# Moving a layer normalisation in the cross-attention loop ahead of a reciprocal, with GpSimd held until it is done

### What does this kernel compute?

```python
x = x + attn(layernorm(x), Wqkv, Wout)             # 8 heads of 64, rotary, causal window of 64
x = x + xattn(layernorm(x), ctx, w_q, w_k, w_v, w_o)  # 16 heads of 64, keys and values from ctx, causal
x = x + ffn(layernorm(x), W_fc, ln_w, ln_b, W_proj)

def layernorm(x): return (x - mean(x)) / sqrt(var(x) + 1e-5)
def ffn(x):                                        # hidden width 1024, weights rounded to -1, 0, 1
    h = gelu(x @ ternary(W_fc).T)
    return (layernorm(h) * ln_w + ln_b) @ ternary(W_proj).T
```

### Which lines change?

In VectorE's part of the cross loop the normalisation of the feed-forward input is moved from behind the reciprocal of tile 5 to ahead of it. In GpSimd's part a wait is added: behind the reciprocal root of the same normalisation, and ahead of the product of tile 4, GpSimd waits until VectorE has written the normalised input.

```diff
 # VectorE, b_step
                 if n is not None:
                     x_lo(X, n)
-                recip(X, i, 5)
                 if not start:
                     x_norm(C, m)
+                recip(X, i, 5)
                 o_lo(X, i, 0)
                 mask_max(X, i, 6)
 # GpSimd, b_step
                 if m is not None:
                     p_norm(X, i, 3)
                     x_rstd(C, m)
+                    pool.wait_ge(C.xn_ready, m + 1)
                 p_norm(X, i, 4)
                 if n is not None:
                     ctx_lo(n)
```

### What does the profiler show before the change?

One profiled execution on the slowest core, in us unless ns is written; L12 is line 12 of the kernel. 1 busy time (PEld: TensorE's weight loads), 2 busy tenths in 40 slices (PEclk: granted clock), 3 DMA queues, 4 the chain that ended last, 5 costly groups with the idle time before them and its releaser, 6 DMA issues.

```text
span 566.5 us, 14220 instructions
## 1 busy us (share of the span) xinstructions
PE 517.2 (91%) x5238; PEld 464.9 (82%) x5238; DVE 393.0 (69%) x821; ACT 364.6 (64%) x1148; POOL 251.0 (44%) x246
## 2 busy tenths in 40 slices
PE   7777999999999999989999999999999999996875
PEld 7666878887888898978988889889889889876864
DVE  5778788988864564879776586676577675573654
ACT  4266557566766687866775876776686586666431
POOL 3675676677643332330741452361371362251420
PEclk9989999999999999989999999999999999997988
DMA  8301100110010310000000000000020000000001
GB/s 283 131 2 39 39 18 22 37 37 18 22 57 2 135 34 3 20 1 2 20 2 2 1 20 3 0 19 0 0 74 0 19 0 0 19 2 1 19 1 37
DMA packets 11148, 16.13 MB, mean 28 GB/s; under 512 B 736, under 2 KB 9184, under 8 KB 11104
## 3 DMA queue, kind: packets, MB, share of 16 engines
q1 hardware_dynamic: 11104, 15.54, 8.1%
HBM read 13.44 MB, written 2.10 MB: 27 GB/s over the span
## 4 chain that ended last, share of the span: by engine, by line
PE 55%; DVE 14%; issue 11%; POOL 10%; ACT 8%; DMA 1%; SPq 0%; POOLq 0%; ACTq 0%; DVEq 0%
PE ps_p L372 7%; PE ps_p L374 6%; PE ps_p L373 6%; PE ps_o L396 5%; ACT prob L810 5%; POOL ropec L1444 4%; PE ps_s L506 4%; PE ps_t L407 3%; PE ps_x L372 3%; PE ps_x L374 3%; PE ps_x L373 3%; POOL prob L1437 2%; PE ps_p L522 2%; PE ps_p L531 2%; DVE prob L1104 2%
## 5 line engine op out<-in xcount | busy, mean ns | idle before, releaser
L810 ACT ACTIVATE prob<-prob,mx 128x128 f32<-128x128 f32 x384 | 148.8, 391 | 53.5 <-DVE mx L1108 53.5
L1437 POOL TENSOR_TENSOR prob<-prob,rc 128x512 f32<-128x512 f32 x96 | 100.0, 1045 | 125.5 <-DVE rc L1124 125.5
L810 ACT ACTIVATION_READ_ACCUMULATOR prob<-prob,mx 128x1 f32 x384 | 72.6, 189 | 0.0
L1108 DVE TENSOR_REDUCE mx<-prob 128x4 f32<-128x512 f32 x96 | 65.8, 686 | 3.2
L798 ACT ACTIVATE probT<-ps_t 128x512 f32<-128x512 f32 x96 | 51.8, 592 | 15.2 <-PE ps_t L407 14.8
L1444 POOL TENSOR_TENSOR ropec<-ropec,ropes 128x256 f32<-128x256 f32 x64 | 47.2, 761 | 6.0 <-DVE ropes L1145 6.0
L1510 POOL TENSOR_TENSOR grstd<-gvareps,neghalf 128x1 f32<-128x1 f32 x16 | 8.9, 555 | 92.1 <-DVE gvareps L1309 92.1
L1104 DVE TENSOR_TENSOR prob<-ps_s,mask_c 128x512 f32<-128x512 f32 x64 | 43.7, 683 | 7.1 <-PE ps_s L506 7.1
L1124 DVE RECIPROCAL rc<-sm 128x4 f32<-128x4 f32 x96 | 16.4, 173 | 45.4 <-ACT prob L810 45.1
L1128 DVE TENSOR_TENSOR ol<-ps_o,oh 128x512 fp32r<-128x512 f32 x48 | 32.7, 681 | 19.0 <-ACT oh L798 19.0
L372 PE MATMUL ps_p<-xh,w1h 128*128 128x256 f32 x128 | 38.0, 297 | 4.8 <-DVE ropes L1145 3.3
(11 more groups left out here) (154 smaller groups left out, 1724.9 us busy)
## 6 DMA issues: line engine op xcount, KB each, us to landing
stage<-wx SPq DMA_DIRECT2D x8, 512.0 KB, 3.4
craw<-ctxT SPq DMA_DIRECT2D x8, 256.0 KB, 2.5
out<-x_sb SPq DMA_DIRECT2D x8, 256.0 KB, 2.1
x_sb<-x SPq DMA_DIRECT2D x1, 1536.0 KB, 11.4
w1raw<-wqkv SPq DMA_DIRECT2D x2, 512.0 KB, 7.2
fraw<-wfcT SPq DMA_DIRECT2D x1, 1024.0 KB, 4.8
fraw<-wprojT SPq DMA_DIRECT2D x1, 1024.0 KB, 7.4
x_sb<-x SPq DMA_DIRECT2D x2, 256.0 KB, 4.8
```

The source lines that it names most:

```text
L810: last = nc.scalar.activation(p, p, ACT.Exp, bias=mx[:, t % 4, h:h + 1], accum_out=sm[:, t % 4, h:h + 1])
L1108: nc.vector.tensor_reduce(mx[:, t % 4, :], four(prob[:, t % 4, :]), AX_X, ALU.max, negate=True).then_inc(ph.maxed, 1)
L1437: tt(p, p, bcast(rc[:, t % 4, :], P), ALU.mult).then_inc(ph.normed, 1)
```

### How fast was the old version?

| | before |
|---|---|
| median of three runs | 567.48 us |
| profiled execution | 568.3 us, span 566.5 us, mean granted TensorE clock 0.982 |
| TensorE busy | 517.2 us, 91% of the span |
| VectorE busy | 393.0 us, 69% |
| ScalarE busy | 364.6 us, 64% |
| GpSimd busy | 251.0 us, 44% |
| chain that ended last | TensorE 55%, VectorE 14%, issue 11%, GpSimd 10%, ScalarE 8% |

### What did the forecast say?

TensorE, busy 91% of the span, was taken to set the cross loop's pace. Five steps at 0.8 to 1.0 us plus 0.5 us each for first and last gave about 5.5 us: 562.0 us, 8 in 10 between 559.0 and 565.2.

### What happened to the run time?

Change in run time: -1.7%.

| | after |
|---|---|
| median of four runs | 557.79 us (557.09 to 558.48); before, in the same runs, 567.88 us |
| ratio after / before | 0.9832, 95% interval 0.9812 to 0.9852 |
| profiled execution | 558.12 us, span 556.3 us, mean granted TensorE clock 0.988 |
| TensorE busy | 514.7 us, 93% of the span |
| VectorE busy | 383.4 us, 69% |

The account below looks back on a forecast made before the run.

Parts of the forecast that it names:

- the five regular steps: Cross loop: fn moved into VectorE's gap before the reciprocal shrinks TensorE's wait by 0.8 to 1.0 us per step.
- ScalarE could use only 0.95 of 1.8 us: Regular step: the maximum comes some 1.8 us earlier, but ScalarE's q_t copy ends at 328.17, so only 0.95 is usable.
- the undisturbed 0.82 us of fn: VectorE's normalisation: with GpSimd held, both halves take about 0.82 us instead of 2.29 and fit into the gap.
- the term of the first and last full steps: First and last full steps of the cross loop: fn is on the path too, an estimated 0.5 us gained each.
- The strongest counter-argument: Seven steps: GpSimd's 1 us delay makes TensorE wait about 1 us each, nothing gained, 571 us; slower given 0.06.

### Why was the prediction only partly right?

**The main cause.** The kernel went from 567.88 to 557.79 us because the normalisation of the feed-forward input (the tile fn) left VectorE's path to the maximum of score tile 6, in two ways, an earlier start and an undisturbed fn, that count in different steps of the cross loop: one first full step (m of 0), five regular ones, and a last one without a next group. The regular steps gave 4.9 us and the two outer ones 4.8, about half of it because TensorE's clock fell less behind shorter waits. The direction and mechanism were forecast; 5.5 us of gain were forecast, about 9.5 came, and 557.79 us lies below the forecast range of 559.0 to 565.2.

**Right: the five regular steps.** The forecast said that fn, 2.29 us long and placed behind a reciprocal, delays the maximum, then ScalarE's exponentials and its k_t copy, for which TensorE waits 1.0 us; and that, done in VectorE's gap of 1.03 us ahead of the reciprocal, it would give TensorE 0.8 to 1.0 us per step. The steps went from 45.26 to 44.29 us, 4.9 us over five, with TensorE busy 44.30 of 44.30 us in the step after. That ScalarE could use only 0.95 of 1.8 us was right too: its exponentials now start directly behind the q_t copy.

**Half right: what the two edits are for.** The forecast counted on the undisturbed 0.82 us of fn (it became 0.73). In the regular steps that was not needed: with the move alone, without GpSimd's wait, fn still took 2.42 us beside GpSimd, and the steps took 44.33 us. The earlier start is what counts there. The hold alone, GpSimd's wait without the move, gave 45.14 us, since cl came late and TensorE waited 0.64 us for it. In the first and last full steps, where the gap is short or missing, the undisturbed fn counts more: with the move alone TensorE's longest waits there were still 2.30 and 4.55 us (2.34 and 5.25 before), with the hold alone they were 0.75 and 3.58. In the profile of the hold alone, taken on the fastest of its seven executions, the two steps were as short as with both edits (40.89 and 34.53 us). The move alone shortened them by 1.37 and 1.73 us all the same; 0.65 us of this is an earlier hTl in the last step, and the rest goes with a higher granted clock. As whole kernels the move alone took 560.07 us, the hold alone 564.51.

That GpSimd's work lengthens fn can be read from the kernel before. VectorE's timeline of the two halves, and GpSimd's of the same time:

```profile
324.87 1.24 DVE L1087 TENSOR_SCALAR fn<-x_sb,f_mv,f_rstd 128x256 f32 x1
...
326.04 1.13 DVE L1087 TENSOR_SCALAR fn<-x_sb,f_mv,f_rstd 128x256 f32 x1
```

```profile
324.68 1.29 POOL L1469 TENSOR_TENSOR cl<-craw,ch 128x512 fp32r<-128x512 f32 x1
325.92 1.09 POOL L1437 TENSOR_TENSOR prob<-prob,rc 128x512 f32<-128x512 f32 x1
```

Each half ends about 0.15 us behind the end of a GpSimd instruction (326.11 behind 325.97, 327.17 behind 327.01); with GpSimd held the two take 0.73 us together. The Trainium skill says in "SBUF — State Buffer", section "Who interferes with whom", that VectorE's faster modes for one input and GpSimd need the same pair of ports, and that whoever starts first keeps it for its whole instruction while the other stands still. By that rule each half waits for one GpSimd instruction to end, and this trace agrees.

**Wrong: the term of the first and last full steps.** "An estimated 0.5 us each" was the step that failed; the forecast gave no row for it. They gave 2.4 us each (43.35 to 40.92, 37.06 to 34.65 us); with the change in these two steps alone the kernel gained 4.1 us. Two things were missing from the term:

- Shorter waits, 2.4 us of the 4.8. In the first full step VectorE also makes the weights ternary, and ScalarE waits for a maximum that VectorE takes behind that work: the exponentials came 1.1 us earlier (247.75 to 246.61 us; the step itself began 0.14 us earlier), and with them the q_t copy for which TensorE waits, 2.34 us before and 0.76 after. In the last step the wait for hTl went from 5.25 to 3.64 us. A wait of 0.82 us for fn was exchanged there for one of 1.18 us for GpSimd's held product.
- TensorE's clock, 2.5 us. Behind the wait of 2.34 us the granted clock read 0.64 and 0.53, behind that of 5.25 us 0.50, half of full, that is 1.2 GHz. In the first step it fell inside the burst behind the wait: until 250.68 us a matmul began every 0.12 us, from there on every 0.21. With unread matmuls in these two waits of the kernel before, which bring nothing that TensorE waits for any earlier, it stayed at 1.00, and the two steps became 1.43 and 2.60 us shorter. The same fill on top of the change won nothing in the first step and 1.55 us in the last. So the change gave back 1.43 and 1.05 us of clock. The whole runs point the same way, if less sharply: filling won 3.3 us before the change and 1.1 behind it. The forecast had read the granted clock nowhere, though the mean of 0.982 stood on the page.

ScalarE's and TensorE's waits in these two steps, before and then after:

```profile
247.75 0.40 ACT L810 ACTIVATE prob<-prob,mx 128x128 f32<-128x128 f32 x1 [2.22 <-DVE mx L1108]
250.02 0.35 PE L372 MATMUL ps_p<-ch,w 128*128 128x256 f32 x1 [2.34 <-ACT q_t L909]
...
507.02 0.63 PE L380 MATMUL ps_x<-const,fn 128*128 128x128 f32 x4 [0.82 <-DVE fn L1087]
...
514.56 0.55 PE L542 MATMUL ps_x<-wpj,hTh 128*128 128x256 f32 x1 [5.25 <-DVE hTl L1320]
```

```profile
237.57 0.39 PE L372 MATMUL ps_p<-ch,w 128*128 128x256 f32 x1 [0.31 <-POOL cl L1469]
...
246.61 0.40 ACT L810 ACTIVATE prob<-prob,mx 128x128 f32<-128x128 f32 x1 [0.63 <-DVE mx L1108]
...
248.89 0.36 PE L372 MATMUL ps_p<-ch,w 128*128 128x256 f32 x1 [0.76 <-ACT q_t L909]
...
500.37 1.09 PE L396 MATMUL ps_o<-probT,vB 128*64 128x128 f32 x16 [1.18 <-POOL prob L1437]
...
505.75 0.36 PE L542 MATMUL ps_x<-wpj,hTh 128*128 128x256 f32 x1 [3.64 <-DVE hTl L1320]
```

The Trainium skill says in "TensorE: Matmul & The Clock Gate", section "HAM oscillation — how this bites in real kernels", that a wait between two bursts of matmuls can throw TensorE back to half rate, so that the next burst starts slow. Read by that rule, a shorter wait can pay twice, as in these steps; that the wait alone does not decide it stands under the open points.

**The strongest counter-argument** was that GpSimd, held for about 1 us, would make cl (the low part of the context, which TensorE multiplies) or a product late in each step (571 us). In the regular steps cl was ready in time. It came 0.31 us late in the first full step, and a product 1.18 us late in the last; both were paid, out of larger gains. The hold alone shows how near it was: held 2.05 us instead of 0.93, GpSimd cost TensorE 0.64 us per step.

**Open.** What decides whether the clock falls, beside the wait, was not separated, nor how much of it is chance: with the move alone the clock stayed at 1.00 behind a wait of 2.30 us, and with the change in the regular steps alone it fell to 0.57 behind one of 2.23. With the move alone three of four executions had a mean clock of 0.988 or more, of the kernel before two of fourteen. The split of 2.4 and 2.5 us rests on single profiles; the medians carry it only as 3.3 against 1.1 us, with intervals of about 1 us on either side.

### What carries over to other kernels?

Price a change in the first and last passes of a loop by their own rows: other engines bind there, and the term put down for them here without a row was off by a factor of five. Where TensorE waits for long, read the granted clock of the window behind the wait; a change that shortens the wait may also give back the slow matmuls, and a few unread matmuls in the wait tell how much that is. When two engines slow each other down, moving the short instruction into an idle gap can be worth more than keeping the other engine away, and whether the holding pays depends on who needs the held engine's next result.

### What did the runs show of the hardware?

- The spread between executions of the kernel before goes with the clock: of 14 timed ones, those with a mean granted clock of 0.988 took 565.68 and 566.37 us, those with 0.979 took 567.56 to 569.25 us. Holding the clock up in two waits was worth 3.3 us with no other change, a third of what the change gave.
- The same wait does not always lower the clock. Waits of 2.34 and 2.23 us were followed by 0.53 to 0.64 in two profiles, one of 2.30 us by 1.00 in a third, and waits for q_t of 0.75 to 0.85 us by 1.00 in the three that had them.
- A short GpSimd instruction seems to suffer as a short VectorE one does: the reciprocal root of 128x2 values took 1.24 us beside VectorE's scaling of g, and 0.69 us in the first full step, which has no such scaling. No run tested this by itself.
